# A graph-attention and masked-attention kernel: the keys' f16 high halves come from a casting load instead of a ScalarE copy

### What is the reference?

```python
x, adj = ...                      # (4096, 512) f32, (4096, 4096) int32
# layer 0: graph attention, 8 heads of 64
hp = einsum('nd,hdf->hnf', x, W)
f_src = einsum('hnf,hf->hn', hp, a[:, :64]); f_dst = einsum('hnf,hf->hn', hp, a[:, 64:])
e = leaky_relu(f_src[:, :, None] + f_dst[:, None, :], 0.2)
att = softmax(where(adj[None] > 0, e, NEG_FILL), axis=-1)
x = layernorm(x + elu(heads_to_columns(einsum('hij,hjf->hif', att, hp))))
# layer 1: attention with 8 heads of 64 and given keys x2 and values v
q = heads(x) * 64 ** -0.5; k = heads(x2); vv = heads(v)
scores = where(adj > 0, einsum('hnd,hmd->hnm', q, k), NEG_FILL)
x = layernorm(x + heads_to_columns(einsum('hnm,hmd->hnd', softmax(scores), vv)))
```

### Which lines change?

GpSimd loads each pair's keys a second time from `x2`, with a cast from f32 to f16, straight into `khi`. The load of pair 0 follows the memset that waits for the last projection, that of pair 1 follows it as soon as the stacking of pair 0 has landed, and those of pairs 2 and 3 stand behind the roots of the bounds of pairs 1 and 2. ScalarE's `key_high` is gone. VectorE's `key_low` now waits for both whole loads, and the sync engine waits for the whole high half ahead of the stacking.

```diff
@@ sync: load_k, stack_keys @@
                     else:
-                        sp.wait_ge(k_hi, c * PIECES)
                         sp.wait_ge(k_lo, c * PIECES)
                         sp.wait_ge(k_sq, c * PIECES)
...
-                    done = c * PIECES + (k + 1) * PIECES // 2
-                    sp.wait_ge(k_hi, done)
-                    sp.wait_ge(k_lo, done)
+                    sp.wait_ge(k_hi, 16 * c + 16)
+                    sp.wait_ge(k_lo, c * PIECES + (k + 1) * PIECES // 2)
@@ gpsimd @@
                 hold(hp_ps, QUARTERS * BLOCKS)
                 nc.gpsimd.memset(vs[:, 0, :, :, F:F1], 1.0).then_inc(v_ones, 1)
 
+                def load_keys_high(c):
+
+                    if c:
+                        hold(kT_in, c * 8 * 16)
+                    nc.gpsimd.dma_start(khi, x2_v[c]).then_inc(k_hi, 16)
+
+                load_keys_high(0)
+                load_keys_high(1)
                 hold(norm_var, 1)
                 nc.gpsimd.tensor_tensor(rstd[:], rstd[:], mhalf[:], ALU.pow).then_inc(norm_root, 1)
...
                     if h % 2 == 1 and h // 2 + 1 < PAIRS:
                         bound_root(h // 2 + 1)
+                        if h // 2 + 2 < PAIRS:
+                            load_keys_high(h // 2 + 2)
                     head_out(pool, nc.gpsimd, hold, h)
@@ scalar @@
-                def key_high(c, i):
-                    cols = slice(i * PW, (i + 1) * PW)
-                    act.wait_ge(k_in, c * 16 + 16)
-                    if c == 0:
-                        act.wait_ge(hp_ps, QUARTERS * BLOCKS)
-                    need(act, kT_in, c * 8 * 16)
-                    act.activation(khi[:, cols], k_s[:, cols], ACT.Copy).then_inc(k_hi, 1)
...
-                    if n in K_FIRST:
-                        key_high(0, K_FIRST[n])
...
-                            if s in (14, 16, 18, 20):
-                                key_high(c, (s - 14) // 2)
@@ vector @@
                 def key_low(c, i):
                     cols = slice(i * PW, (i + 1) * PW)
-                    dve.wait_ge(k_hi, c * PIECES + i + 1)
+                    dve.wait_ge(k_in, c * 16 + 16)
+                    dve.wait_ge(k_hi, c * 16 + 16)
                     nc.vector.tensor_tensor(klo[:, cols], k_s[:, cols], khi[:, cols], ALU.subtract).then_inc(k_lo, 1)
```

### Where does the old version spend its time?

One profiled execution on the slowest core, in us unless ns is written; L12 is line 12 of the kernel. 1 busy time (PEld: TensorE's weight loads), 2 busy tenths in 40 slices (PEclk: granted clock), 3 DMA queues, 4 the chain that ended last, 5 costly groups with the idle time before them and its releaser, 6 DMA issues.

```text
span 522.3 us, 18921 instructions; the slowest of 8 cores (520.1 to 522.3 us)
## 1 busy us (share of the span) xinstructions
PE 470.8 (90%) x7683; PEld 377.8 (72%) x7683; DVE 475.0 (91%) x601; ACT 429.7 (82%) x555; POOL 44.2 (8%) x48
## 2 busy tenths in 40 slices
PE   6897889999999999577979998999989999899991
PEld 6797879999999999476736655666556665566661
DVE  2764999999999998899889999999999999999995
ACT  4776789999999989999749887887878788799970
POOL 2000000000000000000020003120311202121200
PEclk9999999999999999989999999999999999999997
DMA  7969553000000053233360026240370404200002
GB/s 207 327 215 268 219 181 103 5 23 11 15 23 3 3 183 104 82 83 83 114 211 3 1 57 159 112 163 1 84 227 16 163 3 107 58 1 4 1 3 80
DMA packets 9236, 48.41 MB, mean 93 GB/s; under 512 B 1336, under 2 KB 1336, under 8 KB 6208
## 3 DMA queue, kind: packets, MB, share of 16 engines
q1 hardware_dynamic: 9152, 47.21, 30.0%
HBM read 37.75 MB, written 1.06 MB: 74 GB/s over the span
## 4 chain that ended last, share of the span: by engine, by line
PE 55%; DVE 18%; ACT 12%; issue 8%; DMA 4%; POOL 1%; DVEq 1%; SPq 0%; POOLq 0%; ACTq 0%
PE bank L635 13%; PE bank L661 9%; PE bank L751 8%; DVE mask_space L1362 7%; ACT mask_space L936 6%; PE bank L778 6%; PE bank L736 4%; PE bank L756 4%; PE bank L791 4%; PE bank L668 3%; DMA mask_space<-in_xT 2%; DVE x_lo_space L1262 2%; DVE mask_space L1355 2%; ACT mask_space L945 2%; DMA adj_space<-in_adjT 1%
## 5 line engine op out<-in xcount | busy, mean ns | idle before, releaser
L1362 DVE TENSOR_TENSOR mask_space<-mask_space 128x1024 f16<-128x1024 f32 x128 | 157.6, 1280 | 6.2 <-DVE mask_space L1355 3.1
L1017 ACT ACTIVATE mask_space<-bank,shift 128x1024 f32<-128x1024 f32 x128 | 135.6, 1111 | 33.3 <-PE bank L756 28.2
L936 ACT ACTIVATE mask_space<-src_space,dst_up 128x512 fp8e4<-128x512 f32 x224 | 141.2, 714 | 0.0
L668 PE MATMUL bank<-mask_space 128*128 128x65 f16 x1408 | 119.4, 195 | 5.3 <-DVE mask_space L1185 2.5
L661 PE MATMUL bank<-mask_space 128*128 128x130 f16 x1344 | 109.5, 221 | 11.5 <-DVE mask_space L1185 6.7
L778 PE MATMUL bank<-x_hi_space,mask_space 128*128 128x129 f16 x768 | 93.6, 220 | 9.6 <-DVE mask_space L1362 9.6
L791 PE MATMUL bank<-x_hi_space,mask_space 128*128 128x65 f16 x1024 | 99.0, 192 | 0.0
L661 PEld LDWEIGHTS bank<-mask_space 128*128 128x128 fp8e4 x1344 | 85.5, 99 | 12.9 <-issue 12.9
L635 PE MATMUL bank<-w_space,x_hi_space 128*128 128x128 f16 (+1 forms) x1024 | 91.4, 221 | 3.6 <-DVE x_lo_space L1135 1.2
L791 PEld LDWEIGHTS bank<-x_hi_space,mask_space 128*128 128x128 f16 x1024 | 88.4, 98 | 7.2
L668 PEld LDWEIGHTS bank<-mask_space 128*128 128x128 fp8e4 x1408 | 86.5, 98 | 6.0 <-issue 6.0
(11 more groups left out here) (150 smaller groups left out, 673.8 us busy)
## 6 DMA issues: line engine op xcount, KB each, us to landing
mask_space<-in_xT SPq DMA_DIRECT2D x8, 1024.0 KB, 9.7
hp_space<-in_x2T SPq DMA_DIRECT2D x4, 2048.0 KB, 11.3
hp_space<-in_v SPq DMA_DIRECT2D x3, 2048.0 KB, 10.5
adj_space<-in_adjT SPq DMA_DIRECT2D x5, 1024.0 KB, 6.6
x_lo_space<-x_lo_space SPq DMA_DIRECT2D x16, 256.0 KB, 4.1
mask_space<-x_lo_space SPq DMA_DIRECT2D x16, 256.0 KB, 4.1
X<-in_adjT SPq DMA_DIRECT2D x3, 1024.0 KB, 6.2
src_space<-src_scratch SPq DMA_DIRECT2D x8, 256.0 KB, 4.1
```

Of the source, the lines that this page charges most:

```text
L668: last = nc.tensor.matmul(to[:, at : at + F1], rows, both[:, o, :], start=(first and o == 0), stop=(m == UNITS - 1), skip_group_check=True,)
L936: last = act.activation(steps[:, n % STEPS, t * IB : (t + 1) * IB], src_bc[:, h % 2, :], ACT.Relu, bias=dst_up[:, jt, h : h + 1], scale=ST ...
L1017: act.activation(E[:, G % RING, :], psS[G % SCORES], ACT.Exp, bias=shift[:, h : h + 1], scale=SCALE).then_inc(e_ready, 1)
L1362: nc.vector.tensor_tensor(plo[:, G % RING, :], E[:, G % RING, :], Ehi[:, G % RING, :], ALU.subtract).then_inc(plo_done, 1)
```

### How long did it take before?

| What | Value |
|---|---|
| Time, median of 3 runs (lowest to highest) | 524.6 us (524.24 to 524.92) |
| The profiled execution: time / span of its slowest core | 523.88 us / 522.3 us |
| TensorE matmul, busy | 470.8 us (90%) |
| VectorE, busy | 475.0 us (91%) |
| ScalarE, busy | 429.7 us (82%) |
| GpSimd, busy | 44.2 us (8%) |
| The key copies on ScalarE (line 966) | 16, 1.04 to 1.06 us each |
| The subtractions of the keys' low halves on VectorE (line 1262) | 16, median 1.22 us |
| Stacking of pair 0's keys, issued by the sync engine | 8 DMAs, from 226.31 us, over 15.34 us, 4.1 us to landing each |
| Granted TensorE clock, mean of the slowest core | 0.990 |

### Faster or slower?

Run time stayed within half a per cent, up by 0.32%.

The changed kernel takes 526.35 us (median of 8 runs) where the kernel before takes 524.36 us in the same comparison: ratio 1.0032, 95% interval [1.0019, 1.0045]. It is slower by about 1.7 us, where about 1 us of gain was forecast. Some executions fall into a slower state of the chip, which the medians include and the ratio leaves out, so the text goes by the ratio.

The account below looks back on a forecast made before the run. VectorE was taken to set the pace after 280 us and to be slowest from 211 us. Gains of 0.95 + 0.3 = 1.25 us, less 0.25 us for issuing: 524.6 - 1.25 + 0.25 = 523.6 us, range 522.0 to 529.0.

Parts of the forecast that it names:

- The removed copies are worth 0.95 us in layer 0: Graph-attention stage: without the copy at 202.64, VectorE's mask waits at 206.23 and 210.90 shrink by 0.95 us in all.
- The twelve copies in layer 1 are worth 0.3 us: After 280 us: twelve removed copies of 1.05 us each turn into ScalarE idle time, given a gain of 0.3 us.
- The casting load lands in about the 11.3 us of the plain load: GpSimd's loads, each reading 2 MB of f32 and writing 1 MB: timed by the plain load's 11.3 us.
- the keys of pair 0 are there in time: First load, after GpSimd's memset at 197.45: lands near 210, ahead of the subtraction at 218.08 that needs it.
- the norm root is not held up by GpSimd's queue: Second load waits until about 246 us, ahead of GpSimd's power at 261.30 in its queue; 15 us are free for it.
- All that the loads cost is 0.25 us: Four added GpSimd loads: issuing them may slow VectorE a little, for which 0.25 us was taken back from the gain.
- The added waits cost nothing: VectorE's second wait ahead of the low-half subtractions: the prediction's sum has no term for it.
- The way to a slower kernel: Casting load takes some 25 us, holds GpSimd; subtraction at 218.08 and power at 261.30 up to 5 us late: about 530 us.

### Why was the prediction wrong?

The forecast was 523.6 us, a gain of about 1 us, with 522.0 to 529.0 us as range. The measured ratio is 1.0032 [1.0019, 1.0045], a loss of about 1.7 us: inside the range, and on the other side.

**The main cause.** The casting load of pair 1's keys, which GpSimd issues at about 245 us, fills the 16 DMA engines (96.8% busy from 247.5 to 253 us on the slowest core) just when TensorE's next 16 KB of instructions are due. They start, by core, at 249.3 to 253.0 us instead of 248.2 to 249.8 us, TensorE runs dry and stops for 1.0 to 2.4 us in the last gather of layer 0, and VectorE, which carries on from that gather into the layer norm, waits up to 2.4 us. With that load alone added to the kernel before, and ScalarE's copies kept, the kernel is slower by 0.30% [0.15%, 0.45%] and the stretch from GpSimd's memset, which follows the last projection, to the first norm root takes 65.29 instead of 64.07 us. With the load issued 35 us later in the changed kernel that stretch takes 63.00 instead of 64.31 us. The stop differs by core, and the time is that of the slowest: in the profiled execution its core had the longest stop, 2.4 us.

A late block of instructions alone is not enough. Pair 0's casting load at about 197 us stops TensorE as well, for 0.4 to 2.8 us by core near 210 us, and that costs nothing that shows: VectorE sets the pace there, whereas at the last gather of layer 0 it is VectorE that waits for TensorE (2.4 us on the slowest core).

**The second cause.** The subtractions of the low halves got a second wait each, 16 instructions more on VectorE. In the changed kernel one further 8 KB packet of instructions is then loaded in the midst of the output stores (at 522.7 us on the slowest core), and from the second norm root to the end it takes 7.36 instead of 6.50 us. With 12 of the 16 waits taken out that packet is gone, the end takes 6.46 us, and layer 1, from the first norm root to the second, is 0.48 us shorter as well (254.13 instead of 254.61 us). That the packet is VectorE's is concluded from this run and from the counts: such packets start when VectorE has started 1214, 1340 and 1467 instructions, near 128 apart. The kernel before ends at 1452 and the one without copies and loads at 1459, and neither has the packet; the changed kernel ends at 1468.

With the load later and the 12 waits out, all four casting loads kept, the kernel is faster than before: ratio 0.9964 [0.9949, 0.9979]. So these two are what turned the gain into a loss.

Step by step:

- *The removed copies are worth 0.95 us in layer 0, by the wait behind ScalarE's copy at 202.64 us.* Right. With the copies gone and no load in their place, VectorE's masks gain 0.95 us at the one unit behind that copy, the stretch from memset to norm root shrinks by 1.01 us, and the kernel is 0.16% [0.05%, 0.27%] faster.
- *The twelve copies in layer 1 are worth 0.3 us.* Too much: with the copies gone and nothing loaded, layer 1 went from 254.41 to 254.36 us. Nor is a gain hidden there: layer 1 takes 254.12 us with the copies and one extra casting load, and 254.16 us without the copies, with pair 1's load late and the 12 waits out. ScalarE's time there became idle time, as the prediction said.
- *The casting load lands in about the 11.3 us of the plain load; the keys of pair 0 are there in time, and the norm root is not held up by GpSimd's queue.* Right: 11.8 us, GpSimd is occupied for 0.53 to 0.78 us per issue, the first subtraction does not wait, and GpSimd waits 16.82 us for VectorE ahead of the norm root.
- *All that the loads cost is 0.25 us, by slowing VectorE.* This is the step that failed. It priced the load only by who waits for its data and by who issues it, and not by who else needs the DMA engines in those 10 us. In its place the runs showed 1.2 to 1.3 us on the mean core and stops of up to 2.4 us, through TensorE's instructions. No run shows VectorE slowed by the loads: it is busy 474.7 us with them and 475.0 us before. The profile page of the kernel before held the hint: its queue table lists 62 packets of instructions on queue 8, one in 522.3 / 62 = 8.4 us on average, so a load whose transfers last 7 to 9 us meets one nearly always. What the page does not tell is whether TensorE has slack there.
- *The added waits cost nothing.* They were not in the sum at all. Taking 12 of the 16 out shortened the end by 0.9 us and layer 1 by 0.48 us.
- *The way to a slower kernel: a casting load of 25 us that holds GpSimd, 530 us.* The side was right, the mechanism was not: the load was fast and GpSimd free.

In numbers, for the mean core: -1.0 us for the copies, +1.3 us for the stopped TensorE, +0.2 us in layer 1 and +0.9 us from the second norm root to the end add up to 1.4 us by the rounded terms, and to 0.24 + 0.20 + 0.86 = 1.30 us by the stage means. The slowest core of the profiled execution has 1.3 us more of layer 0 than the mean (65.58 against 64.31 us), 2.6 us in all; its span is 2.5 us over that of the slowest core before (524.8 against 522.3 us), in one execution each. The measured 1.7 us, from all the runs, lies between the two sums.

The Trainium skill, "Runtime: NRT & Kernel Launch", section "Instruction fetch mechanics", says that each engine streams its instructions in 16 KiB blocks over a DMA queue of its own, fetching ahead, and that the cost of crossing a block is mostly hidden. The traces agree for TensorE's 16 KB packets as long as no large load is under way (after 195 us TensorE has no such stop on any core of the kernel before), and show where hiding ends: with a load whose transfers last 7 to 9 us across the fetch. The packets of the second instruction queue here are 8 KB, about 128 instructions of VectorE apart, and the measurement decides. The Trainium skill, "DMA: Bandwidth & Descriptors", section "Queues, rings and completion order", says that a DMA engine takes turns between queues only after a whole packet of descriptors (9 to 17 is typical there). The late start fits this: the casting load has 8 data descriptors on each engine, mostly of 0.625 us each, so about 5 us in a row. No run here tells it from other ways to be late.

### What carries over to other kernels?

A DMA that nobody waits for can still stop an engine: the instruction streams come through the same 16 DMA engines. Before a large load is put into a quiet stretch, look where the packets of the instruction queues fall, whether the engine has its next block by then, and whether another engine waits for it there: a stop of up to 2.8 us near 210 us cost nothing, one of up to 2.4 us near 253 us cost 1.3 us. Moving the load by 35 us was worth 1.3 us here, at no cost. And count instructions, not only busy time: 12 redundant waits were worth 0.9 + 0.48 = 1.4 us by the stage times, most of it by the end, where one more block of instructions was loaded among the last stores.

### What did the runs show of the hardware?

- A plain 2 MB load through the hardware queue delays TensorE's instructions as much as the casting one through the software queue: stops of 0.4 to 3.3 us against 1.3 to 2.2 us with the casting load in the same place.
- The cast from f32 to f16 in the DMA is nearly free: 11.8 us from issue to landing for 2 MB read and 1 MB written, against 10.9 us for the plain load of the same keys in the same kernel.
- Relieving ScalarE of 4.2 us ahead of the end of layer 0 gave only 1.0 us: in the changed kernel it waits 2.16 us at 219.49 us for TensorE's key norms and 4.4 us for VectorE's division, which it did not or hardly did before (1.6 us for the division).
- One instruction more or less can be worth 0.3 us. Layer 1 took 254.4 us in the kernel before, but 254.1 us in the kernel before with either extra load. The whole difference comes in one place: ScalarE's exponential at 421.23 us, core 0 before, has 0.28 us more idle time ahead of it than the same one with the casting load added, where ScalarE has one wait more in its program.

```profile
421.23 1.11 ACT L1017 ACTIVATE mask_space<-bank,shift 128x1024 f32<-128x1024 f32 x1 [1.18 <-PE bank L751]
```

```profile
424.59 1.12 ACT L1022 ACTIVATE mask_space<-bank,shift 128x1024 f32<-128x1024 f32 x1 [0.90 <-PE bank L759]
```

In the records of the kernel before, two neighbouring wait instructions of ScalarE start 0.33 us apart there on every core, and 0.06 us apart with either extra load; an 8 KB instruction packet starts 0.7 us later on core 0. So the extra wait seems to have moved the end of a block of instructions, as with VectorE's 12 waits. No run varied this alone.
